# Attention over 32 images: the small transfers, stores and reloads go from the sync queue to ScalarE, and the softmax inverses are laid out by tile

## What was changed

ScalarE issues the inverses' store and spread, the output's store and the reload of `x_in`, each at the end of a step of its own (`transfers`); the sync queue issues the first loads and then the moves alone. Centring stands in steps 1 and 2 of a batch instead of 0 and 1, and the copy to `u_high` in step 3 instead of 2. The inverses lie in DRAM as tile by row instead of row by tile, so that the store writes 512 single values and VectorE reads 32 neighbouring values in a run instead of every fourth value.

```diff
+INV_STORE_LAG, INV_SPREAD_LAG = GROUP + 1, GROUP + 5
+STORE_LAG, RELOAD_LAG = OUT_LAG + 1, OUT_LAG + 3
-CENTRE_STEPS, HIGH_STEP, LOW_STEP = (0, 1), 2, 3
+CENTRE_STEPS, HIGH_STEP, LOW_STEP = (1, 2), 3, 3
...
         @block.sync
-            def store(pair, parity):
-                sp.wait_ge(out_ready, (2 * pair + parity + 1) * GROUPS)
-                sp.dma_start(out_v[...], x_in[...]).then_inc(out_stored[parity], 16)
...
-            def store_inverses(group, g):
-                sp.wait_ge(inv_ready, group + 1)
-                sp.dma_start(inverses[g % 2], inv_sum[:, slot:slot + GROUP]).then_inc(inv_stored[g % 2], 16)
-            def spread_inverses(group, g):
-                sp.wait_ge(inv_stored[g % 2], (group - g % 2) * 8 + 16)
-                after(sp, scaled_ready, group - 1)
-                row = inverses[g % 2].rearrange("p t -> (p t)").partition_broadcast(P)
-                sp.dma_start(inv_rows[:, g % 2, :], row).then_inc(inv_spread[g % 2], 16)
-            def moves(group, g, reload=None, first=False):
+            def moves(group, buf):
                 for a in range(BLOCKS):
-                    move(group, g % 2, a)
-                    if a == 1 and not first:
-                        spread_inverses(group - 1, (g - 1) % PAIR_GROUPS)
-                    if a == 1 and reload:
-                        reload()
-                store_inverses(group, g)
+                    move(group, buf, a)
...
+            for g in range(PAIR_GROUPS):
+                moves(g, g % 2)
+            with sp.Fori(1, PAIRS) as pair:
+                for g in range(PAIR_GROUPS):
+                    moves(pair * PAIR_GROUPS + g, g % 2)
...
         @block.scalar
+            def store_inverses(group, g):
+                act.wait_ge(inv_ready, group + 1)
+                act.sem_inc(act_waits)
+                after(act, inv_spread[g % 2], (group - g % 2) * 8)
+                act.sem_inc(act_waits)
+                slot = g % (INVERSES // GROUP) * GROUP
+                with nc.allow_non_contiguous_dma(reason="512 values"):
+                    act.dma_start(inverses[g % 2].rearrange("t p -> p t"), inv_sum[:, slot:slot + GROUP],
+                                  ).then_inc(inv_stored[g % 2], 16)
+            def spread_inverses(group, g):
+                act.wait_ge(inv_stored[g % 2], (group - g % 2) * 8 + 16)
+                act.sem_inc(act_waits)
+                after(act, scaled_ready, group - 1)
+                act.sem_inc(act_waits)
+                row = inverses[g % 2].rearrange("t p -> (t p)").partition_broadcast(P)
+                act.dma_start(inv_rows[:, g % 2, :], row).then_inc(inv_spread[g % 2], 16)
+            def store(pair, parity):
+                act.wait_ge(out_ready, (2 * pair + parity + 1) * GROUPS)
+                ...
+                act.dma_start(out_v[...], x_in[...]).then_inc(out_stored[parity], 16)
+            def reload(pair, parity):
+                act.wait_ge(out_stored[parity], 16 * pair + 16)
+                ...
+                act.dma_start(x_in[...], x_v[...]).then_inc(x_ready[parity], 16)
+            def transfers(pair, j, last):
+                event = lagged(pair, j, INV_STORE_LAG)
+                if event:
+                    store_inverses(event[0] * PAIR_GROUPS + event[1], event[1])
+                event = lagged(pair, j, INV_SPREAD_LAG)
+                if event:
+                    spread_inverses(event[0] * PAIR_GROUPS + event[1], event[1])
+                event = lagged(pair, j, STORE_LAG)
+                if event and event[1] % GROUPS == GROUPS - 1:
+                    store(event[0], event[1] // GROUPS)
+                event = lagged(pair, j, RELOAD_LAG)
+                if event and event[1] % GROUPS == GROUPS - 1 and not last:
+                    reload(event[0], event[1] // GROUPS)
             def step(pair, j, last=False):
+                compute(pair, j, last)
+                transfers(pair, j, last)
+            def compute(pair, j, last):
...
         @block.vector
             def scale_values(group, g):
-                nc.vector.tensor_tensor(sums, sums, inv_rows[:, g % 2, :].rearrange("p (a i t) -> p a t i", a=BLOCKS, t=GROUP),
+                nc.vector.tensor_tensor(sums, sums, inv_rows[:, g % 2, :].rearrange("p (t a i) -> p a t i", a=BLOCKS, t=GROUP),
                                         ALU.mult).then_inc(scaled_ready, 1)
...
-    inverses = nc.dram_tensor("inverses", (2, P, GROUP), F32, kind="Internal").ap()
+    inverses = nc.dram_tensor("inverses", (2, GROUP, P), F32, kind="Internal").ap()
```

More of the change, by code:

```diff
@@ L115, in attention_program @@
         sp_waits = sem("sp_waits")
+        act_waits = sem("act_waits")
         ident_zeroed = sem("ident_zeroed")
@@ L177, in load @@
                              ).then_inc(x_ready[parity], 16)
-            def store(pair, parity):
-                sp.wait_ge(out_ready, (2 * pair + parity + 1) * GROUPS)
-                sp.dma_start(out_v[:, bass.ds(2 * pair + parity, 1), :].rearrange("p b t -> p (b t)"),
-                             x_in[:, bass.ds(x_slot(pair, parity), TOKENS)]).then_inc(out_stored[parity], 16)
             def move(group, buf, a):
@@ L197, in move @@
                                  ).then_inc(moved[a], 16)
-            def store_inverses(group, g):
-                sp.wait_ge(inv_ready, group + 1)
-                sp.sem_inc(sp_waits)
-                slot = g % (INVERSES // GROUP) * GROUP
-                sp.dma_start(inverses[g % 2], inv_sum[:, slot:slot + GROUP]).then_inc(inv_stored[g % 2], 16)
-            def spread_inverses(group, g):
-                sp.wait_ge(inv_stored[g % 2], (group - g % 2) * 8 + 16)
-                sp.sem_inc(sp_waits)
-                after(sp, scaled_ready, group - 1)
-                sp.sem_inc(sp_waits)
-                row = inverses[g % 2].rearrange("p t -> (p t)").partition_broadcast(P)
-                sp.dma_start(inv_rows[:, g % 2, :], row).then_inc(inv_spread[g % 2], 16)
-            def moves(group, g, reload=None, first=False):
-                for a in range(BLOCKS):
-                    move(group, g % 2, a)
-                    if a == 1 and not first:
-                        spread_inverses(group - 1, (g - 1) % PAIR_GROUPS)
-                    if a == 1 and reload:
-                        reload()
-                store_inverses(group, g)
-            def reload(pair, parity):
-                sp.wait_ge(out_stored[parity], 16 * pair + 16)
-                load(pair + 2, parity)
+            def moves(group, buf):
+                for a in range(BLOCKS):
+                    move(group, buf, a)
             for rnd in range(STAT_ROUNDS):
@@ new lines, in spread_inverses @@
+            def spread_inverses(group, g):
[7 more added lines that the diff above has]
+                act.wait_ge(out_ready, (2 * pair + parity + 1) * GROUPS)
+                act.sem_inc(act_waits)
+                act.dma_start(out_v[:, bass.ds(2 * pair + parity, 1), :].rearrange("p b t -> p (b t)"),
+                              x_in[:, bass.ds(x_slot(pair, parity), TOKENS)]).then_inc(out_stored[parity], 16)
@@ new lines, in reload @@
+            def reload(pair, parity):
+                act.wait_ge(out_stored[parity], 16 * pair + 16)
+                act.sem_inc(act_waits)
+                act.dma_start(x_in[:, bass.ds(x_slot(pair, parity), TOKENS)],
+                              x_v[:, bass.ds(2 * pair + (4 + parity), 1), :].rearrange("p b t -> p (b t)"),
+                              ).then_inc(x_ready[parity], 16)
+            def transfers(pair, j, last):
[11 more added lines that the diff above has]
+                    reload(event[0], event[1] // GROUPS)
```

## The computation

```python
x: (32, 128, 32, 32)                    # batch, channels, 1024 tokens
mean, var over (batch, h, w) per channel
t = (x - mean) * rsqrt(var + 1e-5) * gamma + beta     # -> (b, 1024, 128)
k, q, v = split((t @ W_kqv.T + b_kqv), 3)             # named q, k, v in the code
s = q @ k.T / sqrt(128)
o = softmax(s) @ v
out = (o @ W_proj.T + b_proj) back to NCHW + x
```

## Baseline

| what | value |
| --- | --- |
| time, median of 3 | 931.55 us |
| the profiled execution's own time | 931.55 us |
| its span | 929.7 us |
| TensorE busy | 835.9 us (90%) |
| VectorE busy | 830.8 us (89%) |
| ScalarE busy | 697.9 us (75%) |
| GpSimd busy | 689.6 us (74%) |
| mean busy share of the 16 DMA engines, 400 to 700 us | 0.86 |
| ScalarE idle before the exponentials (L390), ended by the row maximum | 109.8 us in 125 waits |
| ScalarE idle before the centring (L355), ended by the load of x_in | 21.1 us in 27 waits |
| TensorE idle before the scores (L601), ended by the exponentials | 14.7 us in 28 waits |
| spread of the inverses, issued 64 times | first at 87.9 us, last at 915.3 us |
| from issue to landing: moves, reload, store, inverses out, spread | 2.8, 6.2, 3.6, 3.5, 3.9 us |

### One profiled run, no edit

The page is one execution under the profiler, slowest core; times in us unless marked ns, Lnnn a source line. Parts: engine busy times, 40 slices in busy tenths (PEclk is TensorE's granted clock), DMA queues, the critical chain, the costliest instruction groups (busy, mean ns, idle before and its releaser), DMA issues.

```text
span 929.7 us, 14500 instructions
## 1 busy us (share of the span) xinstructions
PE 835.9 (90%) x3789; PEld 673.7 (72%) x3789; DVE 830.8 (89%) x908; ACT 697.9 (75%) x1005; POOL 689.6 (74%) x325
## 2 busy tenths in 40 slices
PE   1057999999999999999999999999999999999985
PEld 1045877777787777787877777778777777787874
DVE  7979989999999899999998999999889999999971
ACT  1058877888787778887877788878777888887761
POOL 0015887878777788787877788878788888787884
PEclk9999999999999999999999999999999999999997
DMA  9927798888888888888888888888888888888884
GB/s 342 409 73 175 187 225 215 220 203 232 220 211 223 215 216 218 204 230 222 212 222 213 214 219 206 230 218 213 218 212 216 211 216 224 219 217 221 206 220 123
DMA packets 82685, 201.96 MB, mean 217 GB/s; under 512 B 28912, under 2 KB 29424, under 8 KB 82672
## 3 DMA queue, kind: packets, MB, share of 16 engines
q1 hardware_dynamic: 81408, 201.54, 83.2%
q10 hardware_dynamic: 1264, 0.27, 0.1%
HBM read 50.60 MB, written 16.91 MB: 73 GB/s over the span
## 4 chain that ended last, share of the span: by engine, by line
issue 20%; DVE 16%; DMA 16%; SPq 15%; PE 14%; POOL 12%; ACT 6%; DVEq 1%; ACTq 0%; POOLq 0%
DMA pt_raw<-turned 13%; SPq L195 13%; POOL pt_low L288 10%; PE value_sums L624 5%; DVE neg_max L474 5%; DVE turned L485 5%; DVE value_sums L498 3%; POOL u_low L278 2%; ACT probs L390 2%; ACT pt_high L383 2%; PE scores L601 2%; PE scores L603 2%; PE scores L602 2%; DVE stats L432 2%; ACT u L355 2%
## 5 line engine op out<-in xcount | busy, mean ns | idle before, releaser
L288 POOL TENSOR_TENSOR pt_low<-pt_raw,pt_high 128x1024 fp32r<-128x1024 f32 x256 | 613.9, 2407 | 164.4 <-ACT pt_high L383 119.7
L390 ACT ACTIVATE probs<-scores,neg_max 128x1024 f32<-128x1024 f32 x256 | 286.2, 1118 | 114.3 <-DVE neg_max L474 109.8
L485 DVE STREAM_TRANSPOSE turned<-probs 128x1024 f32<-128x1024 f32 x256 | 315.6, 1233 | 37.1 <-DMA pt_raw<-turned 37.1
L474 DVE TENSOR_REDUCE neg_max<-scores 128x1 f32<-128x1024 f32 x256 | 308.6, 1205 | 17.1 <-PE scores L603 16.9
L383 ACT CAST pt_high<-pt_raw 128x1024 fp32r<-128x1024 f32 x256 | 266.9, 1043 | 34.9 <-DMA pt_raw<-turned 34.8
L601 PE MATMUL scores<-u_high,y_high 128*128 128x512 f32 x512 | 210.5, 411 | 17.2 <-ACT probs L390 14.7
L602 PE MATMUL scores<-u_low,y_high 128*128 128x512 f32 x512 | 200.5, 392 | 0.0
L603 PE MATMUL scores<-u_high,y_low 128*128 128x512 f32 x512 | 200.2, 391 | 0.0
L624 PE MATMUL value_sums<-pt_high,v_high 128*128 128x512 f32 x512 | 139.2, 395 | 7.9 <-ACT pt_high L383 7.9
L624 PE MATMUL value_sums<-pt_high,v_low 128*128 128x512 f32 x512 | 138.5, 394 | 0.0
L624 PE MATMUL value_sums<-pt_low,v_high 128*128 128x512 f32 x512 | 136.6, 389 | 0.0
(11 more groups left out here) (61 smaller groups left out, 509.6 us busy)
## 6 DMA issues: line engine op xcount, KB each, us to landing
pt_raw<-turned SPq DMA_DIRECT2D x1024, 128.0 KB, 2.8
turned<-in_x SPq DMA_DIRECT2D x32, 512.0 KB, 8.8
x_in<-in_x SPq DMA_DIRECT2D x32, 512.0 KB, 6.2
inv_rows<-inverses SPq DMA_DIRECT2D x64, 256.0 KB, 3.9
out_dram<-x_in SPq DMA_DIRECT2D x32, 512.0 KB, 3.6
inverses<-inv_sum SPq DMA_DIRECT2D x64, 2.0 KB, 3.5
w_in<-in_w_kqv ACTq DMA_DIRECT2D x1, 192.0 KB, 4.2
wp_in<-in_w_proj ACTq DMA_DIRECT2D x1, 64.0 KB, 5.2
```

The lines of the kernel that those rows point to most:

```text
L288: nc.gpsimd.tensor_tensor(slab(pt_low[:, buf, a]), pt_raw[:, a, :], slab(pt_high[:, buf, a]).bitcast(F32), ALU.subtract).then_inc(pt_low_r ...
L390: nc.scalar.activation(probs[:, j % PROBS, :], scores[j % 2][:, :], ACT.Exp, bias=neg_max[:, s:s + 1], scale=1.0, accum_out=row_sum[:, s:s ...
L474: nc.vector.tensor_reduce(neg_max[:, j % SMALL:j % SMALL + 1], scores[j % 2][:, :], axis=AX.X, op=ALU.max, negate=True).then_inc(max_ready, 1)
L485: nc.vector.transpose(turned[:, buf, :, :, t, :].rearrange("p q m i -> p m q i"), probs[:, j % PROBS, :].rearrange("p (m q j) -> p m q j", ...
```

## A guess before measuring

TensorE's own work was taken as the nearer floor, with about 25 us idle; 52 us of VectorE savings (25 and 27) were to yield two thirds of it: 931.5 - 17 = 914 us, between 898 and 936.

## Measured

New time over old: 1.164, so slower.

The changed kernel takes 1083.6 us (median, 1078.95 to 1087.89) against 930.7 us before: the ratio is 1.164, interval [1.159, 1.170]. It was forecast faster, at 914 us, and is slower by 153 us.

The account below looks back on a forecast made before the run.

Parts of the forecast that it names:

- priced the inverses' store by its issue alone: Inverses' store: 0.56 us of issue on the sync queue; on ScalarE, one of six issues per batch, some 0.45 us each.
- The rival: ScalarE's issues and waits hold back the exponentials, half of 2.7 us exposed in 32 batches: 950 us; chance of slower 0.16.
- two thirds of the transposes' 37.1 us wait for the moves go: Transposes on VectorE: with the moves alone on the sync queue, 25 us of their wait for buffers goes.
- the scaling falls from 1,084 towards 654 ns: Scaling on VectorE: reading the inverses in runs brings it near 654 ns, 64 x 0.43 = 27 us.
- TensorE's own work as the nearer floor: TensorE, busy 290.3 of 300 us, can give up only its idle 3.2%, about 25 us from 100 to 880 us.
- the 17 us that were forecast as gain: Whole kernel: about two thirds of TensorE's 25 us idle time is gained, because the waits change places.
- The range: Whole kernel: time between 898 and 936 us around the predicted 914 us.

## Looking back

### Why the prediction was wrong

The main cause of the slowdown is that the softmax inverses are stored as 512 single values of 4 bytes per group. The changed kernel takes 1083.6 us; a kernel with every part of it but the single values (128 pieces of 16 bytes, the fast read kept, the inverses then in the wrong order) takes 921.4 us. The singles cost about 162 us in 64 stores, 2.5 us for each 2 KB.

- **The step that failed is one that the prediction never took.** It priced the inverses' store by its issue alone (0.56 us on the sync queue, some 0.45 us on ScalarE), and put at nothing, without a reason, what its 512 pieces do to the DMA engines, though the page before had their share at 0.86 in the steady part, and the diff says 512. Measured, against the changed kernel with the layout put back to 16-byte pieces: the same 2 KB lands in 8.0 us instead of 2.2, the engines' share is 0.93 instead of 0.83, and the moves, which nobody touched, land in 5.5 us instead of 3.0. ScalarE then waits 200.2 us for the moves (34.8 before the change) and TensorE 132.0 us for the exponentials (14.7). A store of 512 singles that nothing reads, added to the kernel with the layout put back, took it from 930.0 to 1111.7 us, while the same bytes in 128 pieces left it at 930.0 us. The Trainium skill, "DMA: Bandwidth & Descriptors", section "Rules for kernel authors", says that a strided last dimension lowers to one descriptor per element; the trace agrees, 24,574 more packets for 64 x 384 more pieces. The same page's section "Specifications" puts line rate at transfers from 512 B up, with read-modify-write below. Pieces of 4 and of 16 bytes both lie below, and the extra stores cost 109 ns of one engine's time per single and about 27 ns per 16-byte piece; whether a read-modify-write is in it, no run here shows.
- **The rival, that the issues on ScalarE hold back the exponentials and the kernel ends slower, named the right victim and the wrong culprit.** TensorE did wait 132.0 us for exponentials, but because ScalarE stood waiting 200.2 us for late moves. With the layout put back, and these transfers still on ScalarE, the time is 929.98 us. There ScalarE has 24.7 us of idle time before its casts that no engine and no transfer ends, and 56.9 us with a further issue per group, with no effect on the time. Its idle time before the exponentials, 109.8 us before the change, is 78.8 us with the layout put back: as far as the trace shows, that slack took the issues up.
- **That two thirds of the transposes' 37.1 us wait for the moves go once the moves are alone on the queue, 25 us: measured 2.5 us.** With the layout put back the sync queue holds, after the first loads, only moves, and waits 144.9 us for transposes to be ready, 53.7 us before the change; yet the transposes still wait 34.6 us for the moves, in 29 waits, about one per batch. So the order on the queue wasn't what kept the transposes waiting. What the trace shows is the traffic: while the output's store, the spread and the moves overlap (444 to 448 us) the DMA engines are full, 1.01 at 321 GB/s, and moves issued from 447.7 to 450.3 us land after 4.5 to 5.6 us, against 2.4 us for those issued at 453.2 and 453.7 us; a transpose waits 0.97 us at 455.15 us. In the kernel before, the spread and the reload run beside the moves at that place: 1.02 at 323 GB/s from 448 to 451 us, moves issued from 445.4 to 450.1 us land after 3.9 to 5.4 us, and a transpose waits 0.90 us at 454.38 us. That this traffic makes the wait is read from the traces and wasn't tried by a run. The Trainium skill, the same page, section "Issuing engines are not separate DMA queues", says that transfers of all issuing engines run on the same 16 DMA engines and that issuing from several saves only the issue time; the two traces agree with it, as moves land after 3.0 us with the other transfers on ScalarE's queue and after 2.8 us with them on the same one.
- **That the scaling falls from 1,084 towards 654 ns, worth 27 us of VectorE: right in size, 689 ns and 25 us.** Of these 11 to 12 us reach the time when the singles are taken out (921.4 and 922.9 us against 933.5 us measured beside them, ratios 0.985 and 0.987). The Trainium skill, "SBUF — State Buffer", section "Door 1: The DMA port swizzle", says that SBUF is read in lines of 16 bytes, with a penalty for each access in a new line; with every fourth fp32 value each access is in a new line, and the 1.6 times longer instruction agrees with it.
- **TensorE's own work as the nearer floor, some 25 us below the time before**: in the kernel at 921.4 us TensorE was busy 294.7 of 300 us, in the kernel before 290.3. The floor held, and of the 17 us that were forecast as gain only 9 to 12 were in the change even without the singles.
- **The range** of 898 to 936 us rested on costs of issue alone. The rival at 950 us did so too, and so neither held a kernel in which the shared DMA engines fill up.

### What to carry to other kernels

The bytes of a transfer don't tell its price; look at the number and size of its pieces too. Here 2 KB in 512 pieces of 4 bytes cost the kernel 2.5 us each time it was stored, and in 128 pieces of 16 bytes nothing measurable. With the DMA engines at a share of 0.83, a small scattered store was paid for by the other transfers, so look at the landing times of transfers that the change doesn't touch. Moving transfers to another engine's queue, with the layout as before, left the time at 929.98 us: the transposes' wait for the moves stayed, 34.6 us against 37.1.

### What the runs showed of the hardware

An extra 4-byte piece on its way to DRAM added 109 ns of DMA engine time (224 us x 16 / 32,768), most of it in the packets of the other queue, whose engine time is 740 us with the extra singles and 590 us with the extra 16-byte pieces, for the same packets and bytes. An extra 16-byte piece added about 27 ns (14 us x 16 / 8,192); 128 of them per group left the moves' landing at 3.1 us (3.0) and the time unchanged. TensorE's granted clock was 0.50 for 2.7 us behind an idle stretch of 4.83 us, and matmuls started 0.43 us apart, against 0.23 us at 1.00. On VectorE, reading the 128x512 fp32 operand in SBUF with a step of 16 bytes took 1,084 to 1,091 ns, and in runs of 32 values 689 ns, all else in the instruction the same.
